# 64-expert feed-forward layer in one stage: expert values made turned, routing weights spread over partitions by DMA

## What was changed

The three stages become one, `routed_ffn`, which goes by four groups of 512 tokens, and in a group by 33 chunks of 128 expert columns (two experts; the last is the shared expert and padding). The weights are now the stationary operand and the turned tokens move, so that gate, up and their product come out with expert columns on partitions, as the down products want them; there is no transpose of the product. A routing weight then differs from token to token along the row and by expert over the partitions: the weights of a group are turned on TensorE to 64x512, stored to a scratch tensor in DRAM, and for each chunk a DMA reads two rows of it, each spread over 64 partitions, into one of six buffers `share`. Norm and gate of the next group are cut in pieces and put between the units of the present one. The down products of a unit follow 11 units after its gate and up, its weighing 9 units after.

```diff
--- before.py
+++ after.py
@@ -1492,84 +1492,282 @@
-def grouped_gate(nc, layer, aT, wT, gate_bias, lower, combine):
+def routed_ffn(nc, layer, x, zT, w, consts, scratch):
...
+    GB = 4
+    GROUPS = NB // GB
+    CH = E // 2 + 1
+    N = GROUPS * CH
+    LAG = 11
+    RING, CRING, SRING = 13, 6, 3
+    WEIGH = LAG - 2
...
+        h = m.sb("h", [P, RING, 512])
+        share = m.sb("share", [P, CRING, 512])
+        Gp = [m.ps(f"gate_ps{i}") for i in range(2)]
+        Up = [m.ps(f"up_ps{i}") for i in range(2)]
+        Y = [m.ps(f"y{i}") for i in range(2)]
+        Z, L = m.ps("Z"), m.ps("L")
...
+        def at(n):
+            return divmod(n, CH)
+        def weighed(n):
+            g, c = at(n)
+            return g * (CH - 1) + min(c, CH - 1)
+        def part(i):
+            return slice(i * P, (i + 1) * P)
+        def group_at(n, c):
+            if n < 0:
+                return None
+            g, k = at(n)
+            return g + 1 if k == c and g + 1 < GROUPS else None
...
+        @block.sync
+        def _(sp):
+            for g in range(GROUPS):
+                sp.wait_ge(turnedw_ready, g + 1)
+                sp.dma_start(scratch[:, g * 512:(g + 1) * 512], turnedw[:, :]).then_inc(stored, 16)
+                sp.wait_ge(stored, 16 * (g + 1))
+                for c in range(CH - 1):
+                    i = g * (CH - 1) + c
+                    wait(sp, h_ready, i - CRING + 1)
+                    rows = bass.AP(tensor=scratch.tensor, offset=scratch.offset + 2 * c * NB * P + g * 512,
+                                   ap=[[NB * P, 2], [0, E], [1, 512]])
+                    sp.dma_start(share[:, i % CRING, :], rows).then_inc(landed[i % CRING], 16)
         @block.tensor
         def _(pe):
+            def turn_z(g):
+                pe.wait_ge(z_ready, GB * (g + 1))
+                for j in range(GB):
+                    last = nc.tensor.transpose(Z[:, part(j)], z[:, j, :], consts["ident"][:, :])
+                last.then_inc(zT_full, 1)
+            def logits(g):
+                pe.wait_ge(zT_ready, g + 1)
+                wait(pe, turnedw_ready, g)
+                for j in range(GB):
+                    last = nc.tensor.matmul(L[:, j * E:(j + 1) * E], zT[:, part(g * GB + j)], w["gw"],
+                                            start=True, stop=True)
+                last.then_inc(logit_full, 1)
+            def turn_weights(g):
+                pe.wait_ge(combine_ready, g + 1)
+                for j in range(GB):
+                    last = nc.tensor.transpose(L[0:E, part(j)], combine[:, j, :], consts["ident"][:, :])
+                last.then_inc(turnedw_full, 1)
+            turn_z(0)
+            logits(0)
+            for n in range(N + LAG):
+                if n < N:
+                    g, c = at(n)
+                    src, cols = zT[:, g * 512:(g + 1) * 512], part(c)
+                    if c == 0:
+                        pe.wait_ge(zT_ready, g + 1)
+                    wait(pe, gate_ready, n - 1)
+                    nc.tensor.matmul(Gp[n % 2][:, :], w["gate"][:, cols], src, start=True, stop=True).then_inc(gate_full, 1)
+                    wait(pe, product_ready, n - 1)
+                    nc.tensor.matmul(Up[n % 2][:, :], w["up"][:, cols], src, start=True, stop=True).then_inc(up_full, 1)
+                if n == LAG - 2:
+                    turn_weights(0)
+                if n >= LAG:
+                    g, c = at(n - LAG)
+                    if c == 0:
+                        wait(pe, out_ready, g - 1)
+                    if c < CH - 1:
+                        pe.wait_ge(h_ready, weighed(n - LAG) + 1)
+                    else:
+                        pe.wait_ge(product_ready, n - LAG + 1)
+                    for j in range(GB):
+                        last = nc.tensor.matmul(Y[g % 2][:, part(j)], h[:, (n - LAG) % RING, part(j)], w["down"][:, part(c)],
+                                                start=(c == 0 and j == 0), stop=(c == CH - 1 and j == GB - 1))
+                    last.then_inc(down_done, 1)
+                if (g := group_at(n, 14)) is not None:
+                    turn_z(g)
+                if (g := group_at(n, 16)) is not None:
+                    logits(g)
+                if (g := group_at(n, 31)) is not None:
+                    turn_weights(g)
         @block.scalar
         def _(act):
+            def take_z(g):
+                act.wait_ge(zT_full, g + 1)
+                nc.scalar.copy(zT[:, g * 512:(g + 1) * 512], Z[:, :]).then_inc(zT_ready, 1)
+            def score(g):
+                act.wait_ge(logit_full, g + 1)
+                wait(act, combine_ready, g)
+                nc.scalar.activation(scores[:, :, :], L[:, 0:GB * E].rearrange("p (b e) -> p b e", e=E),
+                                     ACT.Sigmoid).then_inc(scores_ready, 1)
+            def take_weights(g):
+                act.wait_ge(turnedw_full, g + 1)
+                wait(act, stored, 16 * g)
+                nc.scalar.copy(turnedw[:, :], L[0:E, :]).then_inc(turnedw_ready, 1)
+            take_z(0)
+            score(0)
+            for n in range(N):
+                act.wait_ge(gate_full, n + 1)
+                wait(act, product_ready, n - SRING + 1)
+                nc.scalar.activation(gate[:, n % SRING, :], Gp[n % 2][:, :], ACT.Silu).then_inc(gate_ready, 1)
+                if n == LAG - 2:
+                    take_weights(0)
+                if (g := group_at(n, 14)) is not None:
+                    take_z(g)
+                if (g := group_at(n, 16)) is not None:
+                    score(g)
+                if (g := group_at(n, 31)) is not None:
+                    take_weights(g)
...
+            def statistics(g):
+                for j in range(GB):
+                    v.bn_stats(stats[:, j, :], x[:, g * GB + j, :]).then_inc(stats_ready, 1)
+                for j in range(GB):
+                    dve.wait_ge(stats_ready, g * GB + j + 1)
+                    v.bn_aggr(mv[:, j, :], stats[:, j, :]).then_inc(mv_ready, 1)
+                dve.wait_ge(mv_ready, GB * (g + 1))
+                wait(dve, rstd_ready, g)
+                v.tensor_scalar(spread[:, :], mv[:, :, 1], LN_EPS, None, ALU.add).then_inc(spread_ready, 1)
+            def scaled(g):
+                dve.wait_ge(rstd_ready, g + 1)
+                wait(dve, zT_full, g)
+                for j in range(GB):
+                    v.tensor_scalar(z[:, j, :], x[:, g * GB + j, :], mv[:, j, 0:1], rstd[:, j:j + 1],
+                                    ALU.subtract, ALU.mult).then_inc(z_ready, 1)
...
+            def choose(g, piece):
...
+                if piece == 5:
+                    link(v.tensor_tensor(by_group[2], by_group[0], spread_to[2], ALU.mult))
+                    link(v.tensor_tensor(by_group[2], by_group[2], spread_to[3], ALU.add))
+                    for b in range(GB):
+                        last = v.max(best[:, b, :], c4[:, b, :])
+                    link(last)
+                if piece == 6:
+                    for b in range(GB):
+                        last = v.match_replace(a[:, b, :], best[:, b, :], c4[:, b, :], 3e38)
+                    link(last)
+                    link(v.tensor_scalar(a[:, :, :], a[:, :, :], 3e38, None, ALU.is_ge))
...
+                if piece == 8:
+                    link(v.tensor_scalar(total[:, :], total[:, :], 2.5, None, ALU.mult))
+                    wait(dve, turnedw_full, g)
+                    v.tensor_tensor(combine[:, :, :], a[:, :, :], total[:, :].unsqueeze(2).to_broadcast([P, GB, E]),
+                                    ALU.mult).then_inc(combine_ready, 1)
+            statistics(0)
+            scaled(0)
+            for n in range(N + LAG + 1):
+                if n < N:
+                    dve.wait_ge(gate_ready, n + 1)
+                    dve.wait_ge(up_full, n + 1)
+                    wait(dve, down_done, n - RING + 1)
+                    v.tensor_tensor(h[:, n % RING, :], gate[:, n % SRING, :], Up[n % 2][:, :],
+                                    ALU.mult).then_inc(product_ready, 1)
+                if n < 9:
+                    choose(0, n)
+                if WEIGH <= n < N + WEIGH:
+                    i = n - WEIGH
+                    g, c = at(i)
+                    if c < CH - 1:
+                        slot = weighed(i)
+                        dve.wait_ge(landed[slot % CRING], 16 * (slot // CRING + 1))
+                        dve.wait_ge(product_ready, i + 1)
+                        v.tensor_tensor(h[:, i % RING, :], h[:, i % RING, :], share[:, slot % CRING, :],
+                                        ALU.mult).then_inc(h_ready, 1)
+                if n > LAG and at(n - LAG - 1)[1] == CH - 1:
+                    g = at(n - LAG - 1)[0]
+                    dve.wait_ge(down_done, (g + 1) * CH)
+                    v.tensor_tensor(x[:, g * GB:(g + 1) * GB, :], x[:, g * GB:(g + 1) * GB, :],
```

(98 more changed lines are left out.)

## The computation

```python
x = x + _L1_ffn_ref(_layernorm(x, axis=-1), ...)

scores = jax.nn.sigmoid(x @ gate_w.T)
sc = scores + gate_bias[None, :]
group_scores = top_k(sc.reshape(T, 8, 8), 2)[0].sum(-1)   # keep 4 groups of 8 experts
...                                                       # then the 8 best experts of those
tw = tw / (tw.sum(-1, keepdims=True) + 1e-20) * 2.5
w_dense = zeros((T, 64)).at[arange(T)[:, None], tidx].add(tw)
for e in range(64):
    hmid = jax.nn.silu(x @ We_gate[e]) * (x @ We_up[e])   # 128 -> 64
    y = y + w_dense[:, e][:, None] * (hmid @ We_down[e])  # 64 -> 128
y = y + jax.nn.silu(x @ Ws_gate) * (x @ Ws_up) @ Ws_down
```

## Baseline

| | before |
|---|---|
| median of 3 runs | 3425.56 us |
| the profiled execution, its own time | 3429.53 us |
| span of the profiled execution | 3427.7 us |
| TensorE matmuls, busy in the span | 2989.1 us (87%) |
| VectorE, busy in the span | 2145.8 us (63%) |
| first statistics of this layer's norm start | 1142.0 us |
| scores (sigmoid) of the gate, first start | 1161.7 us |
| first gate product of the experts starts | 1192.88 us |
| last add of the layer to x starts | 1597.90 us |
| VectorE product of gate and up, one of 128x512 | 644 ns mean, 144 of them |
| VectorE product with the routing weights, one of 128x512 | 692 ns mean, 128 of them |

### One profiled run, no edit

The page is one execution under the profiler, slowest core; times in us unless marked ns, Lnnn a source line. Parts: engine busy times, 40 slices in busy tenths (PEclk is TensorE's granted clock), DMA queues, the critical chain, the costliest instruction groups (busy, mean ns, idle before and its releaser), DMA issues. The chain is left out here.

```text
span 3427.7 us, 67550 instructions
## 1 busy us (share of the span) xinstructions
PE 2989.1 (87%) x24092; PEld 2213.0 (65%) x24092; DVE 2145.8 (63%) x5295; ACT 1328.5 (39%) x2674; POOL 832.3 (24%) x1204
## 2 busy tenths in 40 slices
PE   7588597979989499999998599788999879699998
PEld 5366364648867367667887499534999457455555
DVE  3277464269976544445664677398854556488885
ACT  3133132425544133334554255301544124455554
POOL 1276552000014100000000200165200444243342
PEclk9899698989999699999999699899999569799999
DMA  1100000000010000000000100000000000000000
GB/s 44 49 2 2 27 2 1 0 5 1 0 77 3 26 1 0 0 0 23 1 0 30 43 6 4 9 0 0 0 1 4 0 35 3 1 1 1 1 1 13
DMA packets 8352, 35.90 MB, mean 10 GB/s; under 512 B 1216, under 2 KB 5840, under 8 KB 6608
## 3 DMA queue, kind: packets, MB, share of 16 engines
q1 hardware_dynamic: 8144, 33.09, 2.6%
HBM read 32.02 MB, written 1.06 MB: 10 GB/s over the span
## 5 line engine op out<-in xcount | busy, mean ns | idle before, releaser
L2378 POOL TENSOR_TENSOR L3f_spots<-L3f_spots,L3f_value 128x256 bf16<-128x256 bf16 x256 | 168.7, 695 | 262.6 <-DVE L3f_spots L2536 262.6
L2490 ACT ACTIVATE L3f_expd<-L3f_A,L3f_offset 128x512 f32<-128x512 f32 x256 | 162.2, 684 | 136.2 <-PE L3f_A L2398 136.2
L1952 DVE TENSOR_TENSOR L1f_h<-L1f_gate,L1f_up_ps 128x512 f32<-128x512 f32 x144 | 92.7, 644 | 181.9 <-ACT L1f_gate L1924 181.2
L2554 DVE SCALAR_TENSOR_TENSOR L3f_gated<-L3f_B,L3f_expd 128x1024 f32<-128x1024 f32 x128 | 156.6, 1224 | 67.2 <-ACT L3f_expd L2490 59.2
L1890 PEld LDWEIGHTS L1f_y<-weights,L1f_hT 128*128 128x128 f32 x1056 | 138.9, 192 | 59.3 <-issue 59.3
L1877 PE MATMUL L1f_gate_ps<-weights,L1f_src 128*128 128x512 f32 (+1 forms) x288 | 138.8, 564 | 31.2 <-POOL L1f_src L1863 31.2
L2398 PE MATMUL L3f_A<-weights,L3f_simsT 64*128 64x512 f32 x512 | 147.4, 651 | 6.2 <-ACT L3f_expd L2490 6.1
L2024 PE MATMUL L2f_values_up<-weights,L2f_values_src 128*128 128x512 f32 x256 | 128.3, 628 | 19.2 <-POOL L2f_values_src L1994 9.9
L2418 PE MATMUL L3f_W<-ident,L3f_gated 128*128 128x128 f32 x1024 | 141.2, 281 | 1.2 <-DVE L3f_gated L2554 1.2
L1890 PE MATMUL L1f_y<-weights,L1f_hT 128*128 128x128 f32 x1056 | 140.9, 275 | 0.0
L1924 ACT ACTIVATE L1f_gate<-L1f_gate_ps 128x512 f32<-128x512 f32 x144 | 81.0, 563 | 153.1 <-PE L1f_up_ps L1878 153.1
(11 more groups left out here) (678 smaller groups left out, 7817.8 us busy)
## 6 DMA issues: line engine op xcount, KB each, us to landing
weights<-in_w_L_ffn SPq DMA_DIRECT2D x1, 6432.0 KB, 17.9
weights<-in_w_L_ffn SPq DMA_DIRECT2D x1, 4644.0 KB, 13.7
weights<-in_w_L_ffn SPq DMA_DIRECT2D x1, 2837.0 KB, 9.7
weights<-in_w_L_attn SPq DMA_DIRECT2D x1, 2244.5 KB, 8.9
weights<-in_w_L_attn SPq DMA_DIRECT2D x1, 2112.0 KB, 7.9
weights<-in_w_L_ffn SPq DMA_DIRECT2D x1, 1996.0 KB, 8.4
weights<-in_w_L_xattn SPq DMA_DIRECT2D x1, 1890.0 KB, 7.0
x<-in_x SPq DMA_DIRECT2D x1, 1024.0 KB, 4.8
```

The source lines that it names most:

```text
L1952: nc.vector.tensor_tensor(h[:, r % ring, 0:n], gate[:, r % ring, 0:n], Up[r % 2][:, 0:n], ALU.mult).then_inc(gated_ready, 1)
L2378: nc.gpsimd.tensor_tensor(spots[:, g, :, :], spots[:, g, :, :], value[:, g, :].unsqueeze(1).to_broadcast([P, nk, K]), ALU.mult).then_inc(s ...
L2490: nc.scalar.activation(expd[:, p % 2, i, :], A[:, i, :], ACT.Exp, bias=offset[:, b % 2, h:h + 1]).then_inc(exp_ready, 1)
L2554: v.scalar_tensor_tensor(gated[:, p % 2, :, :], B[:, :, :], K + 0.5, expd[:, p % 2, :, :], ALU.is_gt, ALU.mult).then_inc(gated_ready, 1)
```

## Forecast, written ahead of the run

The prediction took TensorE to bound the layer's expert loop. The stage would end near 1142 + 8 + 345 + 7 + 19 = 1521 us instead of 1597.9, 77 us less, giving 3349 us, range 3332 to 3385.

## Measured

Run time went up by 7.5%.

| | before | after |
|---|---|---|
| median | 3425.86 us (4 runs, 3424.86 to 3429.4) | 3684.65 us (4 runs, 3683.69 to 3686.63) |
| ratio to before | | 1.0754, 95% interval 1.0736 to 1.0773: slower |
| span of the profiled execution | 3427.7 us | 3684.8 us |
| first statistics of the layer's norm start | 1142.0 us | 1140.1 us |
| first gate product starts | 1192.9 us | 1147.3 us |

The kernel is 258.8 us slower, and all of it lies in the changed stage: its last add starts 261.7 us later. The stage begins its products 46 us earlier (43 forecast), and then needs 712 us from the first gate product to the last add, where it needed 405.

A forecast was written before the change was run, and what follows sets the result against it.

The forecast's parts named there:

- The step that failed: In the expert loop: each of 128 unit loads of 256 KB lands in at most 2.6 us, so it just fits.
- The six buffers overlap landings: In the expert loop: six buffers let landings of the 256 KB loads overlap, each at most 2.6 us.
- The rival: Weight loads: 64 reads of one 2 KB row take 4 us per load, kernel some 3525 us; slower given 0.11.
- The rest of the sum: Changed stage: first group's norm 8 us, 132 units 345 us, turns about 7 us, additions 19 us; ends near 1521 us.
- the first weights: Added in the stage: the first routing weights' way through memory and back, 5 us.
- the gate's turns, the low clock and all bubbles: Beside the units: turning by groups about 7 us, first products at low clock 4 us, bubbles and tail 6 us.

## Looking back

### Why the prediction was wrong

**The main cause.** The change is slower because each load of routing weights runs at 49.7 GB/s, one in 5.27 us, while TensorE needs 2.61 us per unit: 128 loads set 675 of the 712 us from the first gate product to the last add. The load is that slow because its access pattern counts 2 outside (two experts) and 64 inside (the partitions to which one expert's row is spread), and only as many of the 16 DMA engines work on it as that outer count says, here two. The runs show it: with the two source dimensions swapped and nothing else changed (the weights then stand on the wrong partitions) the kernel took 3327.66 us instead of 3684.65; with 2 left outside but a separate row read for each partition it took 3685.57; with 4 outside and 32 inside a load came every 2.64 us and the kernel took 3351.34. The DMA share was 0.13 with 2 outside and 0.26 with 4, that is 2.1 and 4.2 of 16 engines, at about 24 GB/s each. The records of single packets in the traces say the same: from 1210 to 1320 us two packets of 2 KB were under way at once for 91% of the time with 2 outside and never more than four, and four for 78% of the time with 4 outside; each took 84 ns at the median, 24.4 GB/s. With 64 outside, as two DMAs, it was up to 16. A record does not name its engine, so that each of these packets stands for one engine is inferred. The Trainium skill, DMA: Bandwidth & Descriptors, section "Rules for kernel authors", says that an outermost dimension smaller than 16 confines the whole DMA to at most that many engines; the shares and the rates here agree.

**The step that failed** is the price of the load, 5.27 us where at most 2.6 was put. The prediction took it from a load of before, "a row of 8 KB spread over 128 partitions brought 1024 KB in 10.3 us", hence at most 2.6 us for 256 KB, and "it just fits" under the 2.61 us of a unit. That load has the same kind of source, one row read many times, but 128 stands outermost in its pattern. The two were alike in what seemed risky, and unlike in what counted. The diff held the difference in plain sight, in `ap=[[NB * P, 2], [0, E], [1, 512]]`.

**"The six buffers overlap landings"** was no protection. From the start of an issue to the weighing of its load it took 19 to 21 us in the steady part, so that about four loads were under way, not six, and still one came only every 5.27 us. SyncE itself was held up (instruction, count, ns min/median/max, first and last start us):

```profile
L1572 SPq DMA_DIRECT2D L1f_share<-shares x128: 490/5147/7613, 1171.5 to 1833.9; - x128
```

An issue took 5.15 us at the median, and 0.51 us with the two source dimensions swapped. The long issues follow from the slow loads and don't set their pace: the first two issues of the layer took 0.6 and 0.5 us, and yet their loads were used 5.28 us apart.

**The rival named the right place for the wrong reason.** The prediction's way to a slower kernel was a load paced by rereading one row, 4 us each and some 3525 us in all. The loads did pace the stage, at 5.27 us, but rereading is not the cause, since rows of their own left the kernel at 3685.57 us. The chance of 0.11 was set by a mechanism that the mask's load spoke against; the mechanism that held had no chance of its own.

**The rest of the sum was right, and a little cautious.** With each load issued as two DMAs, 64 partitions each, the kernel took 3332.12 us, 0.9732 of before (interval 0.9715 to 0.9748), where 3349 was forecast. In its trace a unit takes 2.61 us, as forecast (gate products at 1489.84 and 1492.45 us). The time from the first statistics to the first gate product is 7.2 us (8 forecast), and TensorE's wait for weighed products is 4.5 us in all (5 forecast for the first weights). From the first gate product to the last add it is 361.8 us; 132 units at 2.61 are 344.5, which leaves 17 us for the gate's turns, the low clock and all bubbles, where 26 were forecast. In all the span was 21.6 us below the forecast (3329.1 against 3427.7 - 77 = 3350.7): some 10 of it are these terms of the stage, and the rest lies in stages that the change doesn't touch: the norm began 2.6 us earlier (1139.4 us), and the stretch behind the last add was 9.1 us shorter. One profile of each kernel can't say why; that stretch varied from 1820.7 to 1829.8 us among all six profiles, the code of those stages being the same.

**TensorE's clock** fell from 1.00 to a mean of 0.85 from 1200 to 1400 us in the changed kernel. That is a consequence: where TensorE waits about 2 us per unit, some of its products run at the lower level of 1.2 GHz (two passes of a gate product are recorded at 1.92 us in place of 1.02), and with the loads made fast the same stretch shows 1.00 again. It did not set the time, since VectorE waited for a load at every weighed unit all the same.

### What to carry to other kernels

For a DMA read the order of the dimensions, not the bytes alone: a broadcast written with the few rows outside and the many copies inside ran at the rate of two DMA engines in 16, and swapping the two dimensions, or issuing one DMA per row, gave it back; rows read once were no faster in the first order. In a profile the mark is a steady rate with a small, constant DMA share: multiply the share by 16 and see whether a dimension of a pattern has that size. When a load is priced by another load of the trace, take one with the same outermost count, and compare its rate with what the consumer takes; loads in flight ahead of the consumer did not make up for the rate here.

### What the runs showed of the hardware that was not expected

- A DMA's rate went with the outer count of its pattern: 2 gave 50 GB/s at a share of 0.13, 4 gave 98 GB/s (all that TensorE's pace asked for) at 0.26, both about 24 GB/s for each busy engine. At 64 outside the same 98 GB/s stood at a share of 0.33 to 0.35, so an engine moved some 18 GB/s while busy. Why the engines are busy for longer when each has a smaller part wasn't tried.
- A small DMA behind slow ones in the same queue is slowed with them: the 128 KB store of weights landed after 14.3 us in the changed kernel and after 3.4 us with the source dimensions of the loads swapped, though the store itself was the same.
